# Node work moved beside the edge messages, look-ups started ahead, softmax joined to the sums, and mixing moved to VectorE, in a stack of four graph layers

### What is the reference?

```python
# third layer (node_feats = relu(layernorm(x)))
msg_input = concatenate([h_src, h_dst, edge_feats], axis=-1)
messages = relu(msg_input @ W_msg1 + b_msg1) @ W_msg2 + b_msg2
agg = segment_sum(messages, dst_idx, num_segments=n)
hx = concatenate([node_feats, agg], axis=-1)
z = sigmoid(hx @ W_z + b_z)
r = sigmoid(hx @ W_r + b_r)
h_tilde = tanh(concatenate([r * node_feats, agg], axis=-1) @ W_h + b_h)
out = (1.0 - z) * node_feats + z * h_tilde
# fourth layer
h = x @ W
edge_e = h[src] @ a[:d_out] + h[dst] @ a[d_out:]
attention = softmax(edge_e, axis=0)
out = segment_sum(attention[:, None] * h[dst], src, num_segments=n_nodes)
```

### Which lines change?

- In the edges' stage, `NodesAhead` takes the place of `Measure`: beside the edges it also normalises all node rows (on ScalarE), turns them on TensorE, multiplies them by the node half of W_z, and stores the turned rows and that product in DRAM. `gated_nodes` loads both instead of the rows: its own normalising, turning and that product go, and VectorE adds the stored part to the other half of z (`add_z`).
- In the gates' stage the three mixing operations are `lift`, `gate` and `lower` on VectorE; GpSimd keeps only the cutting of sums. The candidate's PSUM tile is doubled and parts behind it are delayed by one group more.
- `Lookup` runs up to three groups ahead of the gathers, and its products and choices are synchronised one by one instead of by four.
- The softmax block is joined to the block of the sums; the first `unite` stands ahead of the weights, and each next one behind the messages.

Core of the diff:

```diff
         def choose(g, s, k, back):
-            dve.wait_ge(self.looked, g + 1)
             if back == R:
                 dve.wait_ge(self.noted, g - R + 1)
             for j in range(T):
-                i = nc.vector.scalar_tensor_tensor(
+                dve.wait_ge(self.looked, T * g + j + 1)
+                nc.vector.scalar_tensor_tensor(
                     self.chosen[:, j, :], self.sh.columns[:, :], self.column[:, bass.ds(g * T + j, 1)],
-                    self.psL[:, j, 0:NG * T], ALU.is_equal, ALU.mult, accum_out=self.value[:, s, j:j + 1])
-            i.then_inc(self.found, 1)
+                    self.psL[:, j, 0:NG * T], ALU.is_equal, ALU.mult, accum_out=self.value[:, s, j:j + 1]).then_inc(self.found, 1)
 
         def note(g, s, k, back):
-            dve.wait_ge(self.found, g + 1)
+            dve.wait_ge(self.found, T * (g + 1))
             nc.vector.tensor_copy(self.result[:, bass.ds(g * T, T)], self.value[:, s, :]).then_inc(self.noted, 1)
-        return (choose, 4), (mark, 0), (note, 5)
+        return (choose, 0), (mark, -3), (note, 1)
...
         def look(g, s, k, back):
             pe.wait_ge(self.markT_ready, g + 1)
-            if back:
-                pe.wait_ge(self.found, g)
             for j in range(T):
-                i = pe.matmul(self.psL[:, j, 0:NG * T], self.markT[:, s, j * P:(j + 1) * P], self.table[:, :],
-                              start=True, stop=True)
-            i.then_inc(self.looked, 1)
-        return (look, 3), (turn_marks, 1)
+                if back:
+                    pe.wait_ge(self.found, T * (g - 1) + j + 1)
+                pe.matmul(self.psL[:, j, 0:NG * T], self.markT[:, s, j * P:(j + 1) * P], self.table[:, :],
+                          start=True, stop=True).then_inc(self.looked, 1)
+        return (look, -1), (turn_marks, -2)
 
     def scalar_parts(self, nc, act):
         def turned_marks(g, s, k, back):
             act.wait_ge(self.turned, g + 1)
             if back == R:
-                act.wait_ge(self.looked, g - R + 1)
+                act.wait_ge(self.looked, T * (g - R + 1))
             nc.scalar.activation(self.markT[:, s, :], self.psE[:, :], ACT.Copy).then_inc(self.markT_ready, 1)
-        return ((turned_marks, 1),)
+        return ((turned_marks, -2),)
...
+class NodesAhead:
...
+    def store(self, sp, g, s, k, back):
+        columns = bass.ds(g * (2 * GW), 2 * GW)
+        sp.wait_ge(self.hT_ready, 2 * (g + 1))
+        sp.dma_start(self.rows_turned[:, columns], self.hT[:, :, :].rearrange("p h c -> p (h c)")).then_inc(self.hT_kept, 16)
+        sp.wait_ge(self.z_ready, 2 * (g + 1))
+        sp.dma_start(self.gate_part[:, columns], self.z[:, :, :].rearrange("p h c -> p (h c)")).then_inc(self.z_kept, 16)
+
     def vector_parts(self, nc, dve, passed):
         def count(g, s, k, back):
             dve.wait_ge(self.loaded[s], (k + 1) * 32)
-            if back == R:
-                dve.wait_ge(self.measured, g - R + 1)
             for j in range(2 * T):
-                i = nc.vector.bn_stats(self.stats[:, s, j, :], self.x[:, s, j, :])
+                i = nc.vector.bn_stats(self.stats[:, s % 2, j, :], self.x[:, s, j, :])
             i.then_inc(self.counted, 1)
 
         def measure(g, s, k, back):
+            if back >= 2:
+                dve.wait_ge(self.factors, g - 1)
             wait_apart(dve, self.counted, g + 1, passed)
             for j in range(2 * T):
-                i = nc.vector.bn_aggr(self.mv[:, s, j, :], self.stats[:, s, j, :])
+                i = nc.vector.bn_aggr(self.mv[:, s % 2, j, :], self.stats[:, s % 2, j, :])
             i.then_inc(self.measured, 1)
 
-        def keep(g, s, k, back):
-            at = bass.ds(g * (2 * T), 2 * T)
-            dve.wait_ge(self.measured, g + 1)
+        def invert(g, s, k, back):
             dve.wait_ge(self.rooted, g + 1)
-            nc.vector.tensor_copy(self.sh.mean[:, at], self.mv[:, s, :, 0]).then_inc(self.kept, 1)
-            nc.vector.reciprocal(self.sh.scale[:, at], self.root[:, s, :]).then_inc(self.kept, 1)
-        return count, measure, keep
-    def take_root(self, nc, act):
+            nc.vector.reciprocal(self.root[:, s % 2, :], self.root[:, s % 2, :]).then_inc(self.inverted, 1)
+
+        def centre(g, s, k, back):
+            dve.wait_ge(self.inverted, g + 1)
+            if back >= 2:
+                dve.wait_ge(self.normed, g - 1)
+            nc.vector.scalar_tensor_tensor(self.minus[:, s % 2, :], self.mv[:, s % 2, :, 0], -1.0, self.root[:, s % 2, :],
+                                           ALU.mult, ALU.mult).then_inc(self.factors, 1)
+        return count, measure, invert, centre
+
+    def scalar_parts(self, nc, act, passed):
         def take_root(g, s, k, back):
             act.wait_ge(self.measured, g + 1)
-            if back == R:
-                act.wait_ge(self.kept, 2 * (g - R + 1))
-            nc.scalar.activation(self.root[:, s, :], self.mv[:, s, :, 1], ACT.Sqrt, bias=self.sh.eps[:, :]
+            nc.scalar.activation(self.root[:, s % 2, :], self.mv[:, s % 2, :, 1], ACT.Sqrt, bias=self.sh.eps[:, :]
                                  ).then_inc(self.rooted, 1)
-        return take_root
+
+        def normalise(g, s, k, back):
+            act.wait_ge(self.factors, g + 1)
+            for j in range(2 * T):
+                i = nc.scalar.activation(self.x[:, s, j, :], self.x[:, s, j, :], ACT.Relu, scale=self.root[:, s % 2, j:j + 1],
+                                         bias=self.minus[:, s % 2, j:j + 1])
+            i.then_inc(self.normed, 1)
+
+        def keep_turned(half):
+            def keep(g, s, k, back):
+                act.wait_ge(self.turned, 2 * g + half + 1)
+                if back:
+                    wait_apart(act, self.hT_kept, 16 * g, passed)
+                    act.wait_ge(self.product, 2 * (g - 1) + half + 1)
+                nc.scalar.activation(self.hT[:, half, :], self.psU[:, :], ACT.Copy).then_inc(self.hT_ready, 1)
+            return keep
+
+        def keep_product(half):
+            def keep(g, s, k, back):
+                act.wait_ge(self.product, 2 * g + half + 1)
+                if back:
+                    act.wait_ge(self.z_kept, 16 * g)
+                nc.scalar.activation(self.z[:, half, :], self.psG[:, :], ACT.Copy).then_inc(self.z_ready, 1)
+            return keep
+        return take_root, normalise, keep_turned(0), keep_turned(1), keep_product(0), keep_product(1)
+
+    def tensor_parts(self, pe):
+        def turn(half):
+            def turn(g, s, k, back):
+                if half == 0:
+                    pe.wait_ge(self.normed, g + 1)
+                    if back:
+                        pe.wait_ge(self.hT_ready, 2 * g)
+                else:
+                    pe.wait_ge(self.hT_ready, 2 * g + 1)
+                for j in range(T):
+                    i = pe.transpose(self.psU[:, j * P:(j + 1) * P], self.x[:, s, half * T + j, :], self.sh.ident[:, :])
+                i.then_inc(self.turned, 1)
+            return turn
+
+        def multiply(half):
+            def multiply(g, s, k, back):
+                pe.wait_ge(self.hT_ready, 2 * g + half + 1)
+                if half == 1 or back:
+                    pe.wait_ge(self.z_ready, 2 * g + half)
+                pe.matmul(self.psG[:, :], self.W[:, :], self.hT[:, half, :], start=True, stop=True).then_inc(self.product, 1)
+            return multiply
+        return turn(0), turn(1), multiply(0), multiply(1)
...
-            over_groups(dve, EG, (messages, 3), (count, 0), (measure, 0), (owners, 2), (count_all, 0), (invert, 0), (norm_rows, 0),
-                        (measure_all, 0), (keep_all, 1))
-            dve.wait_ge(every.kept, 2 * EG)
+            count_nodes, measure_nodes, invert_nodes, centre_nodes = nodes.vector_parts(nc, dve, passed)
+            over_groups(dve, EG, (messages, 3), (count, 0), (measure, 0), (invert_nodes, 1), (owners, 2), (centre_nodes, 1),
+                        (count_nodes, 0), (invert, 0), (norm_rows, 0), (measure_nodes, 0))
...
-            over_groups(pe, EG, (turn, 1), (second_layer, 2), (add_up, 3), (first_layer, 1))
+            turn0, turn1, multiply0, multiply1 = nodes.tensor_parts(pe)
+            over_groups(pe, EG, (turn, 1), (turn0, 2), (second_layer, 2), (multiply0, 2), (add_up, 3), (turn1, 2), (first_layer, 1),
+                        (multiply1, 2))
...
-            over_groups(act, EG, (every.take_root(nc, act), 1), (hide, 2), (transposed, 1), (take_root, 0), (store, 4))
+            root_nodes, normalise_nodes, turned0, turned1, product0, product1 = nodes.scalar_parts(nc, act, passed)
+            over_groups(act, EG, (root_nodes, 1), (hide, 2), (turned0, 2), (transposed, 1), (take_root, 0), (product0, 2),
+                        (store, 4), (turned1, 2), (normalise_nodes, 1), (product1, 2))
...
+            def add_z(g, s, k, back):
+                dve.wait_ge(z_in, g + 1)
+                wait_apart(dve, part_in[s % H], (turns(k, s) + 1) * 16, passed)
```

(153 more changed lines are left out.)

59 lines of the change are left out of this document (9 added, 50 removed).

### What did one profiled run look like?

The page is one execution under the profiler, slowest core; times in us unless marked ns, Lnnn a source line. Parts: engine busy times, 40 slices in busy tenths (PEclk is TensorE's granted clock), DMA queues, the critical chain, the costliest instruction groups (busy, mean ns, idle before and its releaser), DMA issues. The chain is left out here.

```text
span 4486.0 us, 81867 instructions
## 1 busy us (share of the span) xinstructions
PE 3474.4 (77%) x17292; PEld 2427.9 (54%) x17292; DVE 3257.4 (73%) x11711; ACT 1829.9 (41%) x3963; POOL 2697.8 (60%) x3536
## 2 busy tenths in 40 slices
PE   4665466999766999956796888889999978865542
PEld 2332233888434999933584555555555545645542
DVE  8776676888433888867676888869999995566552
ACT  5776234888433333323332333356666652310000
POOL 0565574222575655577555777657777767727766
PEclk9898798999899999989997888899999999987766
DMA  0332122555222555522495333245444442214433
GB/s 16 100 89 65 42 51 71 164 163 163 73 52 72 185 190 192 182 62 51 151 336 184 105 105 105 82 130 157 156 157 154 158 134 54 50 49 61 57 51 28
DMA packets 375720, 499.01 MB, mean 111 GB/s; under 512 B 108526, under 2 KB 189464, under 8 KB 375526
## 3 DMA queue, kind: packets, MB, share of 16 engines
q1 hardware_dynamic: 247048, 304.15, 22.2%
q0 software_dynamic: 72128, 91.02, 10.1%
q10 hardware_dynamic: 56448, 102.79, 6.5%
HBM read 353.84 MB, written 143.87 MB: 111 GB/s over the span
## 5 line engine op out<-in xcount | busy, mean ns | idle before, releaser
L1023 POOL COPY nodes_cut<-sums_by_node 128x128 f32 x1568 | 481.5, 348 | 484.9 <-PE nodes_psK L1034 406.4
L933 PE MATMUL edges_psS<-edges_own,edges_x 128*128 128x512 f32 (+3 forms) x1176 | 387.3, 477 | 300.7 <-issue 119.2
L933 PEld LDWEIGHTS edges_psS<-edges_own,edges_x 128*128 128x128 f32 x1176 | 228.8, 204 | 550.9 <-issue 419.2
L1536 POOL DMA_INDIRECT edges_x<-x,edges_ends x392 | 375.4, 958 | 134.5 <-issue 119.2
L2176 POOL DMA_INDIRECT out<-attend_sum_sums,attend_sum_to x196 | 325.5, 1661 | 159.7 <-DMA out<-attend_sum_sums,attend_sum_to 69.6
L255 PE MATMUL attend_sum_psS<-attend_sum_msg,attend_sum_eq 128*128 128x128 f32 x1568 | 235.8, 325 | 214.7 <-DVE attend_sum_msg L2143 214.6
L1247 PE MATMUL nodes_psP<-nodes_weights,nodes_hT 128*128 128x256 f32 x1568 | 372.4, 380 | 0.0
L255 PEld LDWEIGHTS attend_sum_psS<-attend_sum_msg,attend_sum_eq 128*128 128x128 f32 x1568 | 230.5, 239 | 220.4 <-DVE attend_sum_msg L2143 176.4
L711 POOL DMA_INDIRECT sorted_records<-spread_records,spread_to x196 | 192.4, 982 | 240.9 <-DVE spread_to L644 184.2
L1048 PE MATMUL nodes_psP<-nodes_sum_rows,nodes_place 128*128 128x128 f32 x2352 | 332.1, 284 | 0.0
L1048 PEld LDWEIGHTS nodes_psP<-nodes_sum_rows,nodes_place 128*128 128x128 f32 x2352 | 294.2, 192 | 36.1 <-issue 21.1
(11 more groups left out here) (286 smaller groups left out, 9191.2 us busy)
## 6 DMA issues: line engine op xcount, KB each, us to landing
nodes_rank_row<-rank_rows SPq DMA_DIRECT2D x392, 128.0 KB
x<-nodes_new ACTq DMA_DIRECT2D x196, 256.0 KB, 4.5
nodes_x<-x SPq DMA_DIRECT2D x196, 256.0 KB, 4.1
above_rows<-nodes_above_mean SPq DMA_DIRECT2D x98, 260.0 KB
h<-nodes_h ACTq DMA_DIRECT2D x98, 256.0 KB, 2.8
nodes_x<-h SPq DMA_DIRECT2D x98, 256.0 KB
edges_all_x<-x SPq DMA_DIRECT2D x98, 256.0 KB, 2.9
nodes_res<-x SPq DMA_DIRECT2D x98, 256.0 KB, 4.3
```

Of the source, the lines that this page charges most:

```text
L933: i = pe.matmul(psS[:, s % 2, 0:w], x[:, s, j, :], own[:, s % 2, j, 0:w], start=j == T - 1, stop=j == 0)
L1023: i = nc.gpsimd.tensor_copy(self.cut[:, s % 2, j * P:(j + 1) * P], self.so.sums[:, bass.ds(at, P)])
L1536: pool.indirect_dma_start(x[:, s, j, :], None, table, at).then_inc(gathered[s], 16)
```

### How long did it take before?

| | |
|---|---|
| time before | 4496.89 us, median of 3 (4494.89 to 4497.92) |
| the profiled execution | 4487.72 us, its span 4486.0 us |

### What happened to the run time?

Change in run time: +1.2%.

The changed kernel takes 4548.59 us (median; 4546.58 to 4549.08) against 4495.89 us before: 52.7 us slower, ratio 1.0116, 95% interval 1.0104 to 1.0128.

The account below looks back on a forecast made before the run. It took GpSimd to bound the edge messages, and VectorE and TensorE the gates' stage; 22 + 8 - 81 + 7 - 38 = -82 us gave 4420 us, range 4350 to 4500.

Parts of the forecast that it names:

- The gates' stage goes to 6.8 us a group: Gates' stage: shorter VectorE operations bring a group from 7.63 to 6.8 us, saving 81 us, less 7 for a longer drain.
- The edge messages cost 10.5 us a group: Edge messages: added TensorE and ScalarE work raises a group from 10.06 to 10.5 us, +22 us, plus 8 for last stores.
- Look-up ahead and joined softmax give 38 us: Attention: look-up ahead and joined softmax remove about 22 and 9 us, steadier gathers 7; 38 us in all.
- The strongest way to the other side: Message stage: lockstep stretches a group to 12.5 us (+120 us), gates' contention stays, about 4530 us; slower overall given 0.12.
- the transfers pace the gates' stage: Gates' stage, rival raised after the result: loads or their issuing queue set 8.33 us a group, 4549 us; no chance given.
- three operations more are too much for VectorE: Gates' stage, rival raised after the result: moving the tanh gives no gain, 4549 us; no chance given.

### Why was the prediction wrong?

The main cause: the changed kernel is slower because two loops of waits, neither of them in the forecast, set the length of a group in the gates' stage. The first is closed by the mixing on VectorE and takes 8.33 us a group in the steady part, where the kernel before needed 7.55 to 7.63 us. `lift`, the first mixing operation, stands near the head of VectorE's step and waits for the tanh; the tanh stands in ScalarE's list behind `above_mean` and a sigmoid; and `above_mean`, which takes the mean off the finished rows, waits for the centring, the end of VectorE's step before. So 5.64 us of VectorE's step and 2.70 us of ScalarE's share follow one another instead of running side by side. Behind it lay a second loop of 8.06 us through the queue that issues transfers: the new load of z's stored part waits there for VectorE's `add_z`, and the store of `above_rows`, whose tile VectorE's `measure` needs, stands behind that load.

Either loop is enough to keep the kernel slower than before. The changed kernel took 4548.6 us; with the tanh alone moved ahead of `above_mean` 4518.0; with that store alone moved ahead of the loads 4548.4; with the mixing alone back on GpSimd 4526.8; with the tanh and the store both moved 4367.8; with the mixing back on GpSimd and the store moved 4418.9. The stage is 77 us longer than before, the message stage 5 us, the attention 31 us shorter: that, with 10 us between the two profiled executions ahead of the changed stages, is the traces' difference of 61 us, of which 53 stand in the medians.

Point by point:

- **The gates' stage goes to 6.8 us a group, because VectorE's operations shorten when GpSimd no longer mixes, and TensorE's work fits below.** The work was right: three operations of VectorE, weigh, reset and mark, went from 1.34, 1.76 and 1.20 us to 0.68, 0.69 and 0.48, and VectorE was busy for only 547 of 700 us. The step that failed is the one from work to time: the sum of an engine's busy time was taken as the length of the group, without following what the first operation of a step waits for. Forecast for the stage -74 us (81 saved, 7 for a longer drain), measured +77 us. With both loops cut the stage took 641 us instead of 748 and a group 6.37 us in the steady part, less than forecast. A good half of the 0.43 us between comes from adding whole durations: in that run VectorE's operations of 0.67 us start 0.60 us apart.
- **The edge messages cost 10.5 us a group, 22 us more, and 8 us for the last stores.** Over-sized. The gathers' span stayed at 493.8 us (493.6 before), although TensorE's busy time in 450 us rose from 379 to 441 us and ScalarE's from 142 to 360, so the 22 us were 0.2; from the last gather to the gates' first mark it took 4.9 us more, where 8 were counted on.
- **Look-up ahead and joined softmax give 38 us.** Right in kind, a little too large: from the first gather to the first message 277.4 us instead of 309.0. The tail between the last gather and the logits shrank from 30 to 15 us, 15 less where 22 were counted on; from first to last gather it went from 253.3 to 247.1 us (6 where 7 were counted on), and from the logits to the first message from 25.7 to 15.4 us (10 for 9).
- **The strongest way to the other side is that TensorE and ScalarE in lockstep stretch a message group to 12.5 us, and the time is about 4530 us.** The risk was sought in the wrong stage: the message stage grew by 5 us, not by 120, and that 4530 lies near the measured 4548.6 us is chance. Nor does the forecast show how 4530 is reached; with 120 us in place of 22 its own sum gives about 4513, and the rest, for contention that stays, is given no size.
- That the transfers pace the gates' stage, a rival raised after the result, falls: with the orders changed the same bytes moved at 226 GB/s instead of 174. That three operations more are too much for VectorE falls too: with them on VectorE and both loops cut the kernel took 4367.8 us, with them on GpSimd and the store ahead 4418.9 us. With GpSimd mixing VectorE was busy for 546 of 550 us, so its own stretched operations (reset 1.75 us, mark 1.20) cost these 51 us there, 6.85 instead of 6.32 us a group on average; the tanh's place, not moved in that run, did not hold it.

The gap in front of `lift` came back in every group of the steady part, 84 times in 700 us, 1.82 us on average. The Trainium skill, in "Perfetto Trace Analysis", section "Optimization Strategy", says that such consistent bubbles can mean that buffers for the next tile are lacking. Here the traces agree for the second loop only, where the wait was for a tile that a store still read; the first was the order of a list, and neither needed a further tile: the tanh and the store, each moved in its list, together took 181 us off.

### What carries over to other kernels?

When work moves to an engine, write down what its first operation in a step waits for, and follow that wait back through the other engines' lists: if it comes to the end of the same engine's step before, the step costs the chain's whole length, however little each engine has to do. A steady stage in which no engine is full (here VectorE 78%, TensorE 82%, ScalarE 49%) is the sign, and one moved list entry is the test. A second loop can lie right behind the first (here 8.06 us behind 8.33), so that one cut alone shows little (31 us or none, both together 181). A store behind a blocked load in an issuing queue can be part of such a loop.

### What did the runs show of the hardware?

- VectorE's product of two SBUF operands of 128x512 float32 takes 0.67 to 0.69 us with GpSimd's mixing off and 1.75 us beside it; the mark, of one SBUF operand in bfloat16, 0.47 and 1.20 us. The addition with one operand in PSUM (`add_z`) takes 0.68 us in both. The centring, of one small SBUF operand, takes 0.15 us and, begun beside the mixing, 0.63, ending when GpSimd does; GpSimd's last mixing operation takes 1.27 us in the run with the mixing alone back on GpSimd and 1.60 in the one with the store moved too, from which these lines are (start, duration):

```profile
3302.62 1.75 DVE L1832 TENSOR_TENSOR nodes_r<-nodes_r,nodes_hT 128x512 f32<-128x512 f32 x1
...
3303.90 1.60 POOL L1907 TENSOR_TENSOR nodes_t<-nodes_t,nodes_hT 128x512 f32<-128x512 f32 x1
...
3304.30 0.68 DVE L1821 TENSOR_TENSOR nodes_z<-nodes_psZ,nodes_z_part 128x512 f32<-128x512 f32 x1
...
3304.90 0.63 DVE L1864 TENSOR_SCALAR nodes_minus_mean<-nodes_above_mean 128x4 f32<-128x4 f32 x1
```

  The Trainium skill, in "SBUF — State Buffer", section "Who interferes with whom", says that VectorE and GpSimd share a port pair as an exclusive lock, and that an operation with at most one SBUF input outside the two-port modes is not touched by it. The addition and the product agree with that, and the mark and the centring would if they ran in a two-port mode, which no run here shows.
- TensorE's granted clock in the message stage was 0.84 before and 1.00, the 2.4 GHz level, after, with the added transposes and products keeping it busy for 441 instead of 379 of 450 us. The edges' own transposes took 277 ns each instead of 352, their 128-column products 288 instead of 410. That this is part of why the added work cost the stage only 5 us is not shown.
